# A decoder layer on one core: rests to VectorE, normalisations to ScalarE, and a step table per engine

## Chip, cores and metric

The kernel runs on one core of one Trainium2 chip. The metric is the device time of one execution in microseconds. Three executions of the kernel before took 1052.71, 1053.34 and 1053.67 us; the median, 1053.34, is its time.

## What is computed

One decoder layer on 2048 tokens (16 sequences of 128, width 256), in three parts, each followed by a residual and a layer normalisation:

```
x = layernorm(x + attention(x))          # lightning attention, 16 heads of 128, decay, rms norm, sigmoid gate
x = layernorm(x + wkv(key=x, value=ctx)) # a recurrence over time with running maximum, per channel
x = layernorm(x + ffn(x))                # 8 experts, 2 per token, plus 0.2 * one shared expert

# wkv, per step:   y = (A*p + E*v) / (A*q + E),   A, E = exp of differences to the running maximum
# ffn, per token:  two best of 8 softmax gates; position in the expert by a running count; capacity 320 per choice
#                  expert: gelu(x @ w1 + b1) @ w2 + b2 + gelu(x @ wd) @ wu      (hidden 1024, low rank 32)
#                  shared: the same form, on every token
```

## The kernel before

**Exactness.** Matrix products whose factors are split run three times: each factor is held as a leading part (float32r) and a rest (`lead` and `rest`, or `[0]` and `[1]`), and the products are lead x lead, lead x rest and rest x lead. A rest is one subtraction, `full - lead`. Who makes it (VectorE or GpSimd) is part of the kernel's layout.

**Stages.** Tokens go in four groups of 512 (`NG`, `GB` = 4 tiles of 128). In the attention, eight pairs of heads pass over each group (`pair`, 8 x 4 groups). While group g is in the attention, the *mixing* (wkv, normalisations, routing) of group g-1 is run in 29 `STEPS`, one at each of 4 places in each of the 8 pairs: the step at index i stands in pair i // 4 at place i % 4, on all engines. The last group's mixing has no attention to lie beside; it is spread over the shared expert's work, `late_steps(n)`, by the table `LATE` (unit number of each step).

**The middle layer** runs 12 blocks: four of the shared expert (one per group), then eight experts. A block has 9 units (`UNITS`); unit n is numbered through, n = 9 * block + u. Unit u = 0 is the low-rank product, u = 1 to 8 are eighths of the hidden layer. For each unit TensorE runs `up(n)` (6 matmuls, 12 for experts) into one of four PSUM banks, ScalarE runs `gelu(n)` twice (full and leading part), another engine makes the rest, and TensorE runs `down(n)` (12 matmuls, accumulating in `y_ps`) `LAG` = 3 units later. So before `down(n)` the rest of unit n must be there, and `gelu(n)` waits for the rest of unit n-4, as `full` has four buffers. In unit 7 of a block `down` only waits; unit 8 does both. When a block's last `down` is done, VectorE's `evac` adds the result to `y_all` (shared) or scales it (expert), and the next block's first `down` (the `y_ps` product with `wu_sb`, line 1059) waits for that. Unit 36 is the first expert's first unit.

**Who does what in the shared blocks.** Rests of units 1 to 8 (`hidden_rest`, line 678 `rest`) are on GpSimd, those of u = 0 on VectorE. GpSimd also makes the rests of the weights (`rest_w2(0, q)` in units 1, 3, 5, 7), fills `expert_out` with zeros (`fill_out`, units 9 to 16), scatters the rows of each group into the experts' lists by indirect DMA (`scatter`, 8 per group) and sends out the experts' results. All steps on an engine are in the order of its own program; a step that waits holds everything behind it on that engine.

**Mixing, in order.** `ms` root mean square; `sum1` residual; `stats1`, `x1` first normalisation; `key0/1` turned by TensorE; `top` a scan for the running maximum; `diff` to `exp_args_d` the arguments of the exponentials (first pair, then second pair); ScalarE's exponentials stand at the steps `keep_arg_d` and `new_terms`; `num`, `den` two scans; `den_kept` to `quot3` the quotient, with the reciprocal in four quarters of 256 columns on VectorE and the product with `mix` (128 x 1024) on GpSimd in `quot3`; `mix0/1` turned and added, with statistics; `x2` second normalisation into `row`; `x2T0/1` turned into `x2T_now`; `logits`, `choice`, `places` the routing. Both normalisations are on VectorE: (x - mean) * root, the root by GpSimd (`inverse_root`).

**x2 into the middle layer.** A group's x2, turned, is stored to memory and read back into `x2_stage` (`load_x2`, line 448; in the trace it has the name x_stage), split into `feed` by `split_x2(i)` on VectorE at the units in `SPLIT_AT` (before: 5, 14 and, for the last group, behind `logits`, unit 25). SyncE's queue, in order after the attention: w2 of the shared expert (two halves), wd, wu, b1, w1 of expert 0, w2 of expert 0 in two halves, each waiting for w2 rests of the shared expert, then `load_x2(2)`, then `load_rows(0)`.

**Rows of the experts.** `load_rows(e)` reads an expert's 640 rows; for e = 0 it waits for all scatters, for e > 0 for `meta_done` e (VectorE's `meta(e - 1)`, which reads targets and weights out of `rows_in`) and for expert e-1's last turn, as there is one buffer. `turn_slots(e, 0..2)` on TensorE, `copy_slots` on ScalarE and `split_slots` on VectorE bring them into `feed`; for e > 0 in units 2, 4 and 6 of the block before.

```
LATE = dict(ms=2, sum1=2, stats1=4, x1=4, key0=6, key1=6, top=6, diff=7, keep_arg=8, exp_args=9, keep_arg_d=10,
            exp_args_d=10, new_terms=11, num=12, den=13, den_kept=14, num_kept=15, num_new=16, quot1=17, quot2=18,
            quot3=19, mix0=21, mix1=21, x2=22, x2T0=24, x2T1=24, logits=25, choice=26, places=27)
```

Of the kernel before, what the change touches and what calls it, by code (L numbers as in the profile page):

```python
# [69 lines left out]
         "num_kept num_new quot1 quot2 quot3 mix0 mix1 x2 x2T0 x2T1 logits choice places").split()  # L70
# [34 lines left out]
def decoder_layer(nc, xT, x, ctxT, wp, wout, norm_w, slope, mix_w, mix_u, gate_w,  # L105
                  w1, b1, w2, wd, wu, out):
    ctx = ExitStack()
    with ctx:
# [119 lines left out]
        with ExitStack() as scope:  # L228
# [35 lines left out]
            "x_in_ld ctx_ld var_done rstd_done x1_done key_turned key_copied args_done exps_done quot_done "  # L264
# [3 lines left out]
            "w1_ld0 w1_ld1 wd_ld b1_ld w2_ld0 w2_ld1 wu_ld w1_lead w1_split wd_lead wd_split w2_lead w2_split x2_lead x2_split hid_rest hid_rest_e "  # L268
# [44 lines left out]
        USE, RESTS, counts = [], [], {"low_rest": 0, "hid_rest": 0, "hid_rest_e": 0}  # L313
        for n in range(NB * UNITS):
            at, u = divmod(n, UNITS)
            USE.append(len(RESTS))
            for _ in columns(at):
                name = "low_rest" if u == 0 else ("hid_rest_e" if is_expert(at) else "hid_rest")
                counts[name] += 1
                RESTS.append((name, counts[name]))  # L320
# [4 lines left out]

        def quarter(t, q):
            return t[:, q * QUARTER:(q + 1) * QUARTER]

        LATE = dict(ms=2, sum1=2, stats1=4, x1=4, key0=6, key1=6, top=6, diff=7, keep_arg=8, exp_args=9, keep_arg_d=10,
                    exp_args_d=10, new_terms=11, num=12, den=13, den_kept=14, num_kept=15, num_new=16, quot1=17, quot2=18,  # L330
                    quot3=19, mix0=21, mix1=21, x2=22, x2T0=24, x2T1=24, logits=25, choice=26, places=27)
        assert set(LATE) == set(STEPS)
        if LATE["places"] >= FIRST * UNITS:
            LATE["choice"], LATE["places"] = FIRST * UNITS - 1, FIRST * UNITS - 1

        def late_steps(n):
            return [AT[name] for name in STEPS if LATE[name] == n]

# [233 lines left out]
        def _(pool):  # L572
# [60 lines left out]
            def inverse_root(n, to, of):  # L633

                wait_apart(pool, s["var_done"], n, waits)
                g_.tensor_tensor(out=to, in0=of, in1=half[:, 0:GB], op=ALU.pow).then_inc(s["rstd_done"], 1)
# [21 lines left out]
            def mixing(m, at, first_batch=False, late=False):  # L658

                if at == AT["ms"]:  # L660
                    inverse_root(ROOTS * m + 1, rms[:], rms_var[:])
                if at in (AT["stats1"], AT["mix1"]):
                    inverse_root(ROOTS * m + (2 if at == AT["stats1"] else 3), rstd[:, 0:GB], var_eps[:, 0:GB])
                if at == AT["quot3"]:

                    wait_apart(pool, s["quot_done"], m + 1, waits)
# [1147 lines left out]
```

## Time and profile before

| what | value |
|---|---|
| median of three runs | 1053.34 us |
| the profiled execution: time, span | 1055.86 us, 1054.1 us |
| TensorE busy, share of the span | 964.7 us, 92% |
| VectorE, ScalarE, GpSimd busy | 673.5, 474.5, 530.5 us |
| chain that ended last: TensorE, VectorE, DMA, ScalarE | 74%, 15%, 3%, 2% |
| attention | 0 to 624 us |
| shared blocks with the last group's mixing (units 0 to 35) | 624 to 743 us |
| experts (units 36 to 107) | 743 to 1016 us |
| end: last sums, normalisation, store | 1016 to 1054 us |

The profile is one execution. PE is TensorE's matmuls (their ends are modelled and overlap, so times between starts are the better measure), PEld its weight loads, DVE VectorE, ACT ScalarE, POOL GpSimd, SP SyncE. "[5.27 <-DVE x L1368]" says that the engine stood idle for 5.27 us before the instruction, and that the last thing it waited for came from VectorE's line 1368. PEclk is the granted TensorE clock as a share of full speed, 2.4 GHz. What an engine waits for is inferred from semaphores; where it names several, it is the last.

### The profile page before, as it was taken

How to read it: one execution, taken by the hardware profiler on the slowest of the kernel's cores; microseconds unless marked ns; L12 is line 12 of the kernel's file. 1: busy time of each engine (PE TensorE's matmuls, PEld its weight loads, DVE VectorE, ACT ScalarE, POOL GpSimd, SP SyncE). 2: the span in 40 equal slices, each digit the busy share in tenths (PEclk: the TensorE clock that was granted, in tenths of full speed). 3: DMA queues.
4: the chain of work that ended last, by engine and by line, in shares of the span. 5: the costliest groups of instructions: out<-in, count | busy, mean ns of one | idle time of the engine just before them, and what ended most of it. 6: DMA issues, size and time to landing. Idle time of an engine off the chain costs nothing.

```text
span 1054.1 us, 18569 instructions
## 1 busy us (share of the span) xinstructions
PE 964.7 (92%) x6528; PEld 893.9 (85%) x6528; DVE 673.5 (64%) x1172; ACT 474.5 (45%) x881; POOL 530.5 (50%) x440
## 2 busy tenths in 40 slices
PE   5799999999999999999999998989699999999950
PEld 4699998987998988998878987878599999999950
DVE  3755545779766689666898667964345655666516
ACT  3454533342333342333443343735356665666523
POOL 5666663434323473322664346955535544455415
PEclk9899999999999999999999998999999999999985
DMA  7647667675355453556544531500224333333015
GB/s 226 234 150 230 218 239 229 196 237 181 111 189 161 156 182 113 166 158 213 182 146 126 187 132 37 199 27 31 81 99 138 97 116 122 104 105 108 18 56 200
DMA packets 87822, 155.48 MB, mean 147 GB/s; under 512 B 9118, under 2 KB 39106, under 8 KB 87746
## 3 DMA queue, kind: packets, MB, share of 16 engines
q1 hardware_dynamic: 81730, 136.48, 39.7%
q0 software_dynamic: 6016, 17.98, 4.8%
q8 instruction: 48, 0.79, 0.3%
q14 instruction: 28, 0.23, 0.1%
HBM read 111.81 MB, written 43.66 MB: 147 GB/s over the span
## 4 chain that ended last, share of the span: by engine, by line
PE 74%; DVE 15%; issue 3%; DMA 3%; ACT 2%; POOL 1%; SPq 0%; DVEq 0%; ACTq 0%; POOLq 0%
PE proj_ps L836 19%; PE y_ps L1044 11%; PE val_ps L848 8%; PE y_ps L883 7%; PE proj_ps L1037 7%; PE mixed_ps L870 5%; PE score_ps L860 4%; PE score_ps L1037 3%; PE mixed_ps L1037 3%; PE val_ps L1044 2%; PE turn_ps L897 2%; DVE pre L1387 1%; DVE gated L1352 1%; DVE den L1423 1%; DMA rows_in<-slot_rows 1%
## 5 line engine op out<-in xcount | busy, mean ns | idle before, releaser
L836 PE MATMUL proj_ps<-x,w_both 128*128 128x512 f32 x1152 | 298.0, 404 | 10.1 <-DVE x L1537 9.0
L836 PEld LDWEIGHTS proj_ps<-x,w_both 128*128 128x128 f32 x1152 | 210.9, 192 | 48.9 <-DVE x L1537 9.0
L697 POOL TENSOR_TENSOR sq_sum<-sq_sum,square 128x512 f32<-128x512 f32 x64 | 82.7, 1293 | 264.5 <-ACT square L1132 263.9
L678 POOL TENSOR_TENSOR w_p<-w_stage,w_p 128x512 fp32r<-128x512 f32 x72 | 102.8, 1440 | 111.0 <-ACT w_p L1160 76.3
L1044 PE MATMUL y_ps<-w_p,hid 128*128 128x256 f32 x1152 | 152.7, 284 | 1.1 <-POOL hid L678 1.1
L1044 PEld LDWEIGHTS y_ps<-w_p,hid 128*128 128x128 f32 x1152 | 148.2, 192 | 3.7 <-issue 1.5
L1650 DVE TENSOR_TENSOR hid<-full,hid 128x320 fp32r<-128x320 f32 x128 | 83.3, 661 | 92.2 <-ACT hid L1283 92.2
L1126 ACT ACTIVATE tanh_qk<-proj_ps 128x512 f32<-128x512 f32 x128 | 76.0, 597 | 108.2 <-PE proj_ps L836 108.2
L848 PE MATMUL val_ps<-w_both,x 128*128 128x256 f32 x768 | 105.7, 288 | 6.8 <-DVE v_sb L1334 6.8
L883 PE MATMUL y_ps<-wo_both,gated 128*128 128x256 f32 (+1 forms) x768 | 106.1, 288 | 3.3 <-POOL gated L700 3.3
L883 PEld LDWEIGHTS y_ps<-wo_both,gated 128*128 128x128 f32 x768 | 98.1, 190 | 8.6 <-POOL gated L700 5.0
L848 PEld LDWEIGHTS val_ps<-w_both,x 128*128 128x128 f32 x768 | 98.2, 194 | 8.3 <-DVE v_sb L1334 8.1
L700 POOL TENSOR_TENSOR gated<-gated_full,gated 128x512 fp32r<-128x512 f32 x64 | 97.1, 1517 | 8.4 <-DVE gated L1352 5.1
L1126 ACT ACTIVATE tanh_v<-val_ps 128x512 f32<-128x512 f32 x64 | 38.2, 598 | 135.8 <-PE val_ps L848 135.8
L1037 PE MATMUL proj_ps<-feed,w_p 128*128 128x320 f32 (+1 forms) x480 | 88.2, 331 | 0.0
L1334 DVE SCALAR_TENSOR_TENSOR v_sb<-tanh_v,val_ps 128x512 f32<-128x512 f32 x64 | 43.6, 681 | 68.1 <-ACT tanh_v L1126 67.7
L870 PEld LDWEIGHTS mixed_ps<-masked,v_sb 128*128 128x128 f32 x512 | 66.4, 192 | 18.3 <-DVE masked L1339 11.8
L870 PE MATMUL mixed_ps<-masked,v_sb 128*128 128x128 f32 x512 | 69.5, 279 | 8.8 <-DVE masked L1339 6.3
L1037 PEld LDWEIGHTS proj_ps<-feed,w_p 128*128 128x128 f32 x480 | 74.7, 190 | 3.3
L1334 DVE SCALAR_TENSOR_TENSOR q_sb<-tanh_qk,proj_ps 128x512 f32<-128x512 f32 x64 | 43.8, 685 | 42.4 <-ACT tanh_qk L1126 41.9
L1126 ACT ACTIVATE tanh_g<-proj_ps 128x512 f32<-128x512 f32 x64 | 38.2, 598 | 71.8 <-PE proj_ps L836 71.8
L860 PE MATMUL score_ps<-q_sb,k_sb 128*128 128x128 f32 x512 | 67.7, 275 | 0.2
(237 smaller groups left out, 1591.8 us busy)
## 6 DMA issues: line engine op xcount, KB each, us to landing
w_both<-w_parts SPq DMA_DIRECT2D x72, 512.0 KB, 4.5
w_stage<-in_w SPq DMA_DIRECT2D x36, 512.0 KB, 4.4
w_parts<-w_both SPq DMA_DIRECT2D x24, 512.0 KB, 4.8
w_both<-w_parts SPq DMA_DIRECT2D x48, 256.0 KB, 3.2
wo_both<-wo_parts SPq DMA_DIRECT2D x24, 512.0 KB, 5.3
w_stage<-in_wp SPq DMA_DIRECT2D x24, 256.0 KB, 4.8
slot_rows<-init_row POOLq DMA_DIRECT2D x8, 650.0 KB, 4.8
rows_in<-slot_rows SPq DMA_DIRECT2D x8, 650.0 KB, 4.2
```

Of the source, the lines that this page charges most:

```text
L678: g_.tensor_tensor(out=parts_[1], in0=whole, in1=parts_[0].bitcast(F32), op=ALU.subtract).then_inc(s[done], 1)
L700: g_.tensor_tensor(out=gated[r][1][:], in0=gated_full[:], in1=gated[r][0][:].bitcast(F32), op=ALU.subtract)\
L836: m = nc.tensor.matmul(proj_ps[bank][:], w_slot[i][:, a:a + HD], x_parts[g][k][:, c, :], start=(n == 0), stop=(n == len(products) - 1))
L848: m = nc.tensor.matmul(val_ps[:, b, :], x_parts[g][k][:, c, t:t + T], w_slot[i][:, a:a + 2 * HD], start=(n == 0), stop=(n == len(products) ...
L860: m = nc.tensor.matmul(score_ps[:, t], k_sb[r][:, t], q_sb[r][:, t], start=True, stop=True)
L870: m = nc.tensor.matmul(mixed_ps[:, t], v_sb[:, b, r * HD:(r + 1) * HD], masked[r][:, t], start=True, stop=True)
L883: m = nc.tensor.matmul(y_ps[:, b, :], gated[r][i][:, b * T:(b + 1) * T], w, start=False, stop=(last and i == 1), skip_group_check=True)
L1037: m = nc.tensor.matmul(to, lhs, feed[at % 2][k][:, c, cols], start=(j == 0), stop=(j == len(products) - 1))
L1044: m = nc.tensor.matmul(accs[j], hid[n % RING][i][:, j * P:(j + 1) * P], w2_p[k][:, f * C:(f + 1) * C], start=False, stop=(f == FC - 1 and ...
L1126: nc.scalar.activation(to, of, ACT.Tanh, scale=0.5).then_inc(s[done], 1)
L1334: v.scalar_tensor_tensor(out=to, in0=r, scalar=1.0, in1=ps, op0=ALU.add, op1=ALU.mult).then_inc(s[done], 1)
L1650: v.tensor_tensor(rest, full[k % 4][:, 0:cols.stop - cols.start], lead.bitcast(F32), ALU.subtract) .then_inc(s["hid_rest_e"], 1)
```

## The change

- The rests of units 1 to 8 in shared blocks go from GpSimd to VectorE, as they are for experts.
- Both normalisations of the mixing go from VectorE to ScalarE, in the form scale * x + shift. GpSimd makes the root and then the shift, with two further small operations.
- The product of `mix` with the reciprocal goes from GpSimd to VectorE, in quarters behind each reciprocal; there is a new step `quot0`, so that all later steps of the middle groups stand one place later.
- In the last group the table `LATE` has a column per engine. Both pairs of exponentials stand in unit 10.
- The scatters of the group before stand in unit 5 on GpSimd, all eight; those of the last group in unit 28, all eight.
- Shared blocks are evacuated one unit earlier in VectorE's order (u = 1); in front of the last shared block, TensorE runs the product due before the `up`.
- `split_x2` stands in units 5, 9 and 26; `meta(0)` right behind the first expert's splits; expert 1 is turned in units 3, 5, 7 of the block before it.

```diff
-STEPS = ("... num_kept num_new quot1 quot2 quot3 mix0 ...")
+STEPS = ("... num_kept num_new quot0 quot1 quot2 quot3 mix0 ...")
+        def turns_at(at, u):
+            if not is_expert(at + 1) or at + 1 == FIRST:
+                return None
+            e = BLOCKS[at + 1][1]
+            when = (3, 5, 7) if e == 1 else (2, 4, 6)
+            return (e, when.index(u)) if u in when else None
+        LATE = dict(
+            PE=dict(ms=2, key0=6, key1=6, mix0=23, mix1=23, x2T0=26, x2T1=26, logits=26, places=28),
+            ACT=dict(x1=5, key0=6, key1=6, keep_arg_d=10, new_terms=10, x2=25, x2T0=26, x2T1=26, logits=26),
+            DVE=dict(ms=2, sum1=3, stats1=4, top=6, diff=7, keep_arg=8, exp_args=8, keep_arg_d=9, exp_args_d=9, new_terms=10,
+                     num=10, den=11, den_kept=12, num_kept=13, num_new=14, quot0=15, quot1=17, quot2=19, quot3=20, mix0=23,
+                     mix1=23, logits=26, choice=26, places=27),
+            POOL=dict(ms=2, stats1=4, mix1=23, places=28))
...
 # GpSimd
+            def scale_and_shift(n, m, which):
+                links = 2 * (2 * m + which)
+                inverse_root(n, rstd[:, 0:GB], var_eps[:, 0:GB]).then_inc(s["shift_done"], 1)
+                wait_apart(pool, s["shift_done"], links + 1, waits)
+                g_.tensor_tensor(out=shift[:, 0:GB], in0=moments[:, :, 0], in1=rstd[:, 0:GB], op=ALU.mult).then_inc(s["shift_done"], 1)
+                wait_apart(pool, s["shift_done"], links + 2, waits)
+                g_.tensor_tensor(out=shift[:, 0:GB], in0=zero[:, 0:GB], in1=shift[:, 0:GB], op=ALU.subtract).then_inc(s["rstd_done"], 1)
-                if at == AT["quot3"]:
-                    wait_apart(pool, s["quot_done"], m + 1, waits)
-                    g_.tensor_tensor(out=mix[:], in0=mix[:], in1=keep_e[:], op=ALU.mult).then_inc(s["mix_done"], 1)
-                if u and not is_expert(at):
-                    hidden_rest(n)
+                if n == 5:
+                    wait_apart(pool, s["rows_done"], ONE + NG - 1, waits)
+                    for b in range(GB):
+                        for k in range(K):
+                            scatter(b, k)
...
 # TensorE
+                if BLOCKS[min(at, NB - 1)] == ("shared", NG - 1) and u == 0:
+                    down(downs)
+                    downs += 1
                 if n < NB * UNITS:
                     up(n)
...
 # ScalarE
+            def normalise(n, to, done):
+                act.wait_ge(s["rstd_done"], n)
+                for b in range(GB):
+                    i = nc.scalar.activation(to[:, b, 0:C], pre[:, b, :], ACT.Identity, scale=rstd[:, b:b + 1], bias=shift[:, b:b + 1])
+                i.then_inc(s[done], 1)
...
 # VectorE
-                        i = v.reciprocal(keep_e[:, part], keep_e[:, part])
+                        link(v.reciprocal(keep_e[:, part], keep_e[:, part]))
+                        i = v.tensor_tensor(mix[:, part], mix[:, part], keep_e[:, part], ALU.mult)
+            SPLIT_AT = {5: 1, 9: 2, 26: 3}
             for n in range(NB * UNITS):
                 if n == FIRST * UNITS:
                     for turn in range(TURNS):
                         split_slots(0, turn)
+                    meta(0)
                 if u == 0:
                     low_rest(n)
-                elif is_expert(at):
+                else:
                     hidden_rest(n)
-                if at and u == LAG - 1:
+                if at and u == (LAG - 1 if is_expert(at - 1) else LAG - 2):
                     evac(at - 1)
...
-                if n == FIRST * UNITS + 1:
-                    meta(0)
-                for step in late_steps(n):
+                for step in late_steps("DVE", n):
+                    if step == AT["choice"] and n in SPLIT_AT:
+                        split_x2(SPLIT_AT[n])
                     mixing(NG - 1, step, late=True)
```

## Rows read from the trace of the kernel before

**Rows 1.** Busy time by stages: us, then busy us (instructions) per engine, granted clock, DMA.
```profile
624.40:770.40 146.00, 123.47 (x759) 111.51 (x759) 87.85 (x146) 73.14 (x116) 91.93 (x75) 0.92 0.25 86
770.40:1000.00 229.60, 229.60 (x1750) 229.58 (x1749) 136.25 (x292) 143.25 (x315) 118.87 (x98) 1.00 0.30 98
```

**Rows 2.** TensorE's waits, 620 to 770 us: total, times, longest.
```profile
PE turn_ps L897 <- DMA rows_in<-slot_rows: 10.1, 2, 7.4
PE turn_ps L897 <- DVE x L1368: 5.3, 1, 5.3
PE y_ps L1059 <- DVE y_all L1633: 5.1, 2, 3.3
PE y_ps L1044 <- POOL hid L678: 1.1, 1, 1.1
```

**Rows 3.** TensorE's timeline: start, us, instruction, [idle before, what ended it].
```profile
646.53 1.09 PE L897 MATMUL turn_ps<-ident,x 128*128 128x128 f32 x4 [5.27 <-DVE x L1368]
...
648.12 2.49 PE L1037 MATMUL mixed_ps<-feed,w_p 128*128 128x512 f32 x6
...
651.88 1.55 PE L1037 MATMUL proj_ps<-feed,w_p 128*128 128x512 f32 x6
...
654.70 1.53 PE L1037 MATMUL proj_ps<-feed,wd_p 128*128 128x512 f32 x6
...
666.42 0.74 PE L1059 MATMUL y_ps<-wu_sb,low_sb 98*128 98x256 f32 x4 [1.74 <-DVE y_all L1633]
...
695.97 0.73 PE L1059 MATMUL y_ps<-wu_sb,low_sb 98*128 98x256 f32 x4 [3.34 <-DVE y_all L1633]
...
765.71 1.12 PE L897 MATMUL turn_ps<-ident,rows_in 128*128 128x128 f32 x4 [7.37 <-DMA rows_in<-slot_rows]
```

**Rows 4.** VectorE's timeline: the last instruction of meta(0).
```profile
760.90 0.44 DVE L1697 CAST target<-target_f 128x5 uint32<-128x5 f32 x1
```

**Rows 5.** Line 654, the scatters (ns min/median/max; landing); timelines of GpSimd and VectorE.
```profile
L654 POOL DMA_INDIRECT slot_rows<-row,slot_at x32: 967/1035/2888, 353.9 to 739.4; - x32
...
DMA to landing us min/median/max: 2.5/3.1/6.5
...
353.86 2.89 POOL L654 DMA_INDIRECT slot_rows<-row,slot_at  x1 [0.18 <-issue]
...
353.45 2.38 DVE L1398 TENSOR_TENSOR_SCAN top<-step_w,key 128x1024 f32<-128x1024 f32 x1
```

**Rows 6.** Timelines of VectorE, GpSimd (two) and ScalarE: normalisations and their small operations.
```profile
642.16 4.22 DVE L1368 TENSOR_SCALAR x<-pre,moments,rstd 128x256 f32<-128x256 f32 x4 [1.22 <-POOL rstd L636]
...
641.12 1.01 POOL L636 TENSOR_TENSOR rstd<-var_eps,half 128x4 f32<-128x4 f32 x1 [3.14 <-DVE var_eps L1362]
...
1036.24 0.20 POOL L815 TENSOR_TENSOR shift<-end_moments,rstd 128x4 f32<-128x4 f32 x1
...
1036.76 2.07 ACT L1321 ACTIVATE step_w<-ctx_sb,shift,rstd 128x256 f32<-128x256 f32 x4 [26.46 <-POOL shift L817]
```

**Rows 7.** Tile x_stage, 600 to 700 us: ns min/median/max, first and last start, landing.
```profile
L1605 DVE CAST feed<-x_stage x2: 680/1180/1680, 646.3 to 676.4; 128x1024 fp32r<-128x1024 f32 x2
L1607 DVE TENSOR_TENSOR feed<-x_stage,feed x2: 1226/2386/3545, 647.0 to 678.2; 128x1024 fp32r<-128x1024 f32 x2
...
DMA to landing us min/median/max: 5.0/5.5/5.9
```

**Rows 8.** VectorE's timeline: a rest, an evacuation; its groups by line: the reciprocals.
```profile
694.57 1.35 DVE L1633 SCALAR_TENSOR_TENSOR y_all<-y_ps,y_all 128x256 f32<-128x256 f32 x4
...
719.91 0.68 DVE L1643 TENSOR_TENSOR low_sb<-full,low_sb 32x512 fp32r<-32x512 f32 x1
...
L1437 DVE RECIPROCAL keep_e<-keep_e 128x256 f32<-128x256 f32 x16 | 27.7, 1739 | 0.0
```

**Rows 9.** VectorE's timeline: first and last of the places' thirteen instructions, third group.
```profile
613.74 0.22 DVE L1482 TENSOR_TENSOR picked<-onehot,turn_ps 128x64 f32<-128x64 f32 x1 [0.20 <-PE turn_ps L951]
...
615.48 0.17 DVE L1498 COPY row<-best 128x8 f32<-128x8 f32 x1
```

More of the change, by code:

```diff
@@ L324, in rested, with late_steps @@
             eng.wait_ge(s[RESTS[k][0]], RESTS[k][1])
+        def turns_at(at, u):
[4 more added lines that the diff above has]
+            return (e, when.index(u)) if u in when else None
         def quarter(t, q):
             return t[:, q * QUARTER:(q + 1) * QUARTER]
[L329 to L337, printed above, removed]
+        LATE = dict(
[5 more added lines that the diff above has]
+            POOL=dict(ms=2, stats1=4, mix1=23, places=28))
+        if FIRST * UNITS <= 28:
+            LATE["PE"]["places"] = LATE["POOL"]["places"] = FIRST * UNITS - 1
+            LATE["DVE"]["places"] = FIRST * UNITS - 1
+        def late_steps(engine, n):
+            return [AT[name] for name in STEPS if LATE[engine].get(name) == n]
         val_bank = val_ps[:].rearrange("p b c -> p (b c)")
@@ L737, in _ @@
             group(NG - 1, False, ahead=True)
-            def hidden_rest(n):
-                k = USE[n]
-                rest(k + 1, "gelu_done", [h[:, 0:GT] for h in hid[n % RING]], full[k % 4][:], "hid_rest")
             def send(e):
@@ L793, in _ @@
                                 scatter(b, k)
-                elif 0 <= sent < GB:
-                    if sent == 0:
-                        wait_apart(pool, s["rows_done"], ONE + NG, waits)
-                    for k in range(K):
-                        scatter(sent, k)
+                if n == 5:
[3 more added lines that the diff above has]
+                            scatter(b, k)
             if is_expert(NB - 1):
@@ L1095, in _ @@
             outs(NG * NP - 1, 1, True)
-            for step in late_steps(2):
+            for step in late_steps("PE", 2):
                 mixing(NG - 1, step, late=True)
@@ L1116, in _ @@
                     downs += 1
-                if is_expert(at + 1) and at + 1 > FIRST and u in (2, 4, 6):
-                    turn_slots(BLOCKS[at + 1][1], u // 2 - 1)
-                for step in late_steps(n):
+                if turns_at(at, u) is not None:
+                    turn_slots(*turns_at(at, u))
+                for step in late_steps("PE", n):
                     mixing(NG - 1, step, late=True)
@@ L1310, in _ @@
                 leads_of_weights(at, u)
-                if is_expert(at + 1) and at + 1 > FIRST and u in (2, 4, 6):
-                    copy_slots(BLOCKS[at + 1][1], u // 2 - 1)
-                for step in late_steps(n):
+                if turns_at(at, u) is not None:
+                    copy_slots(*turns_at(at, u))
+                for step in late_steps("ACT", n):
                     mixing(NG - 1, step, late=True)
@@ L1649, in hidden_rest @@
                     dve.wait_ge(s["gelu_done"], k + 1)
-                    v.tensor_tensor(rest, full[k % 4][:, 0:cols.stop - cols.start], lead.bitcast(F32), ALU.subtract)                     .then_inc(s["hid_rest_e"], 1)
+                    v.tensor_tensor(rest, full[k % 4][:, 0:cols.stop - cols.start], lead.bitcast(F32), ALU.subtract)                     .then_inc(s["hid_rest"], 1)
             def lead_w2(w, q):
```

62 lines of the change are left out of this document (25 added, 37 removed).

## Prediction, before the changed kernel was run

> **What bounds the kernel now.** I read the busy time by stages first. From 770 to 1000 us, through the experts, TensorE is busy 100% at full granted clock; in the 146 us before (the shared middle layer with the last group's mixing, then the first expert's start) it is busy 123.5 us at a mean clock of 0.92 [rows 1]. So what the change can give lies mostly between 624 and 770 us, and what is gained there reaches the end, because the experts behind it run without a gap. In that stretch TensorE's own waits name the causes [rows 2]: 10.1 us for the experts' rows from memory, 5.3 for x1, 5.1 for the evacuation into y_all, 1.1 for a rest on GpSimd; some 1.0 more stands in two smaller lines. TensorE's timeline places them [rows 3]: x1 before 646.5; evacuations before 666.4 (1.7) and 696.0 (3.3); the rows before 765.7 (7.4), and the other 2.7 before the first expert's first turn. It also shows the price of starting again on a slow clock: a unit lasts 2.82 us when warm (651.88 to 654.70), but after the wait for x1 one `up` takes 2.49 where the next takes 1.55, and the two turns before it 1.59. I count 1.75 us behind each long wait, an estimate from these: 0.94 for the `up` and 0.8 for the turns.
>
> **The change part by part.** I work in the profiled execution's own time (1055.86 us, its span 1054.1; the median of the runs shown, 1053.34, is 2.5 less) and subtract the gain from the median.
>
> *Expert 1's rows.* `meta(0)` moves from behind unit 37's rests to right behind the first expert's slot splits, and expert 1 is turned at units 3, 5 and 7 of its predecessor, no longer 2, 4 and 6. Before, the last of meta's instructions ends at 761.3 and TensorE starts 4.4 later, when the load has landed [rows 3, 4]. After, meta starts some 5 us behind the first expert's first turn, where its splits end (estimated from the two turns, the product and the copy between), and takes 2 to 3; with the load 12.4 us behind that turn. TensorE comes to its own need after the products still due (5.4 us), four `up`s of two halves (1.76 each) and a small one (0.6): 13 us. The 7.4 goes, and its cold start, with 0.6 in hand.
>
> *Expert 0's rows.* All eight scatters of the last group now come in one go when its places are known, not two per unit behind rests. A scatter takes 1.035 us in the median and lands 2.5 after its start at the earliest [rows 5]; eight at 1.5 with the pauses, 2.5 and a load of 4.4 make 18.9 us. Between the places (unit 28) and unit 36 TensorE has seven units of 2.82, 19.7 us. The 2.7 goes, and a cold start. The rest that cost 1.1 in the same stretch waited behind scatters in GpSimd's order; it is on VectorE now, idle there: gone.
>
> *Evacuations* move one unit earlier on VectorE, ahead of its mixing steps. Behind its last product TensorE has one `up`, about half of 2.82; the four evacuating instructions take 1.35 [rows 8], the first two of them before the product's second half is done. For block 1 the 3.3 goes with its cold start: VectorE waits there for the product. Block 0 is another matter.
>
> *The second split of x2* is placed at unit 9 (before: 14), ahead of unit 10's rest and of block 0's evacuation on the same queue. It waits for a load that SyncE issues only behind the load of w2's second half, and that one waits for w2's last rest on GpSimd (unit 7), which now stands behind the eight scatters of the group before (unit 5), so far spread over the mixing. In sum: x1's statistics end at 639.6, 1.3 before the normalisation's root at 640.9 (x1's start at 642.16 [rows 6] less root and hand-over), as sum1 has fewer rests beside it; root and two small operations on GpSimd take 1.0 + 2 x 0.28 (0.20 and a pause) and w2's third rest 1.3: 642.6. Eight scatters at 1.5: 654.6; the last rest 1.3; issue 0.4; a load that took 5.0 to 5.9 [rows 7], say 5.5. It now also meets the fills of expert_out, which no rests on GpSimd pace any more: I add 1 us. So it lands near 662.8; split 0.68 + 1.23 [rows 7], a rest 0.68, evacuation 1.35 and gaps, 4.6 in all: 667.4 against 666.4 before. Loss 1.0 at this point, although x1 comes some 2.9 earlier. Bounds: scatters at 1.3, a load of 5.0 and no meeting give 664.3 (gain 2.1); every scatter at the longest seen, 2.89 and its pause, gives 679.8 (loss 13.4). I take the value near the median.
>
> What a long scatter is the trace shows: the one at 353.86 takes 2.89 and stands under a scan with two inputs, 353.45 to 355.83 [rows 5]. The Trainium skill, page "SBUF — State Buffer", section "SBUF: two separate sides", says that a DMA issued from GpSimd can't get its descriptors written while VectorE runs a 2-port instruction; its section "Who interferes with whom" takes two-input operations for harmless to that. By that rule only casts and scalar operations could hold the scatters here and the sum would be about 1 us better; the row has a scan hold one for nearly 2 us, and I go by the row.
>
> *Normalisations on ScalarE.* Four of its instructions take 2.07 us, after 0.56 for the two small GpSimd operations, where VectorE had 4.2 beside rests [rows 6]. In the middle groups both lie beside gaps: nothing. In the last group the 5.3 us wait becomes some 2.4; that gain is already in the paragraph on x2.
>
> *Rests on VectorE.* 32 instructions of 0.68 [rows 8] come to it. GpSimd's go, and with them what they cost beside VectorE (the same split took 3.54 in one place and 1.23 in another [rows 7]). From 667.4 to the end of the quotients VectorE has two scans of 2.4, six products and sums of 1.23, four reciprocals of 1.74 [rows 8] with a multiplication of 0.4 each, ten rests and an evacuation: 4.8 + 7.4 + 8.6 + 6.8 + 1.4 = 29.0 us. TensorE has eleven units of 2.82 until it turns mix in unit 23, 31 us. So nobody waits: 0. If GpSimd's departure gave nothing back, six operations and four multiplications would cost some 9 more, 7 of them visible.
>
> *One place for the exponentials* saves ScalarE two table loads, and it isn't late: 0. It makes the rest of unit 11 wait some 6 us behind both pairs; that is due about as late, and is ready.
>
> *New waits at units 26 and 27.* Both turns of x2, their copies on ScalarE and the logits now stand in one unit: TensorE waits about 1.1 for the copy. Unit 27's `up` then waits for logits, peak (0.4) and split (0.68 + 1.23), with one product of 1.4 between: 1.2 with gaps. Together 2.3; at best 0.
>
> *Middle groups.* The longer step list moves the places from in front of the second values to behind the first gate. In the last pair of the third group no projection follows, so the mask behind the places is late: they take 1.9 us from 613.74 to 615.65 [rows 9], of which some is covered while the scores end. I take 1.5; bounds 0 and 1.9. In other pairs a projection of 2.8 covers it. GpSimd loses its multiplication of mix; VectorE gains four of 0.4 where it has slack: 0.
>
> **Sum.** 10.1 + 3.3 + 1.1 go, and three cold starts of 1.75 (5.3): 19.8. Against it 1.0 at 666, 2.3 and 1.5: net 15.0. The profiled execution would take 1040.9, the median **1038.3 us**. The 1.0 of smaller waits stays uncounted.
>
> **Rivals.**
> *The load of x2 isn't late.* Then 2.1 is gained at 666, not 1.0 lost, and the other new costs (3.8) are half hidden: 20.0, so 1033; with none of them and the smaller waits gone too 1030.4. For it: half of 32 scatters took 1.035 or less. Against: the fills.
> *Scatters held long.* At 2.3 to 3.0 each, 6 to 12 us more, the gain shrinks to 3 to 9: 1044 to 1050. For it: VectorE runs a scan and two-input operations in just these 12 us. Against: the median.
> *VectorE sets the pace.* If its operations keep the prices they had beside GpSimd, mix is 7 us late: 1045.
> *The rows stay late.* If meta or the last scatter uses up what is in hand, 2 to 9 us come back: 1040 to 1047.
> *Slower than before.* The split at unit 9 is the one place where a single wait can eat everything: 16.0 us are gained without it, so it decides once the evacuation is 18 us later than 666.4 (16.0 and what a measurement must show). For that the load must land at 680, and eight scatters take 29 us, 3.6 each with a pause, against a longest of 2.89. TensorE would show one wait of some 20 us before block 1's first `y_ps`.
>
> **How the numbers follow.** A measurement of this kernel tells 0.2% (2.1 us) from no change. Forecast 0.56 (its own range 1034 to 1043); load in time 0.19; scatters held 0.09; VectorE's pace 0.05; rows late 0.05; slower 0.04; no effect within 0.2% 0.02. Faster 0.94. The range leaves out the best end of the second case and the worst of the third: 1030.5 to 1046.
>
> **What would show it.** In the changed profile: no wait over 1 us for rows_in at expert 1; VectorE idle before the second x_stage split, ended by a DMA; TensorE's wait for y_all 3 to 5 us at block 1's start and none at block 2's; about 1 us each at units 26 and 27; the last mask of the attention 1.5 late; a mean clock of 0.97 or more from 670 to 750. The prediction is wrong if the x_stage load lands over 3 us from 663, if mix ends a long wait, or if waits in the attention grow by more than 2 us.

## The result, and the profile after

The changed kernel takes **1051.66 us** (median of 20 runs, 1047.95 to 1054.09) against 1053.95 us for the kernel before in the same rounds (20 runs): ratio 0.9975, 95% interval 0.9964 to 0.9986. By the medians that is 2.3 us faster, where 15.0 was forecast, and outside the range (1030.5 to 1046). The profiled execution took 1052.89 us, its span 1051.2 us (before: 1054.1). Of the ten executions of the third experiment below, one took 1222.86 us at a mean granted clock of 0.743, where the others took 1054.25 to 1060.15 at 0.965 to 0.968; it is left out of every comparison.

The gain of 2.9 us in span is a difference of two large numbers, and the two come from stages that lie one behind the other. First the stage on which the prediction spent its working: the busy time from the shared layer's first `up` to the first expert's first `y_ps` product (us, then busy us and instructions of PE, PEld, DVE, ACT, POOL; granted clock; DMA), then TensorE's waits from 624 to 780 us (total, times, longest), both of the changed kernel.

```profile
637.87:766.70 128.83, 119.52 (x753) 108.51 (x753) 87.77 (x170) 72.16 (x118) 44.80 (x44) 0.95 0.25 85
```

```profile
PE y_ps L1071 <- DVE y_all L1646: 4.8, 1, 4.8
PE turn_ps L909 <- ACT x L1154: 3.8, 1, 3.8
PE mixed_ps L882 <- DVE masked L1368: 2.5, 1, 2.5
PE turn_ps L953 <- ACT key L1181: 0.7, 1, 0.7
```

Beside [rows 1]: 128.8 us where it was 146.0, and the mean clock 0.95 where it was 0.92. Beside [rows 2]: the 10.1 us for the experts' rows and the 1.1 for GpSimd's rest are gone, x1 fell from 5.3 to 3.8, `y_all` from 5.1 (two waits) to 4.8 (one). From 770 to 1000 us TensorE is busy 100% as before. The two windows do not hold quite the same work: expert 1's first turn lies inside the window of [rows 1] and just behind the other. From the first `up` to the next block's first `y_ps`, where both kernels have done the same, it is 177.2 us before (624.36 to 801.57) and 160.7 after (637.87 to 798.58). So this stage gave 16.5 us.

But it starts later. Its first `up` stands at 637.87, where it stood at 624.36: the attention ahead of it is 13.5 us longer. The first turn of a group's mixing on TensorE marks the groups; in the changed kernel (TensorE's timeline):

```profile
171.22 0.95 PE L920 MATMUL turn_ps<-ones_f,sq_sum 128*128 128x1 f32 x8
...
327.59 0.95 PE L920 MATMUL turn_ps<-ones_f,sq_sum 128*128 128x1 f32 x8
...
483.92 0.95 PE L920 MATMUL turn_ps<-ones_f,sq_sum 128*128 128x1 f32 x8
...
643.62 0.95 PE L920 MATMUL turn_ps<-ones_f,sq_sum 128*128 128x1 f32 x8
```

The periods are 156.4, 156.3 and 159.7 us; before, the same marks stood at 172.41, 324.56, 476.66 and 629.90, periods of 152.2, 152.1 and 153.2. So 4.2, 4.2 and 6.5 us are lost, 14.9 together, of which 1.2 is made up for by the earlier first mark. TensorE's waits in the attention of the changed kernel (165 to 640 us) name two places:

```profile
PE mixed_ps L882 <- DVE masked L1368: 8.6, 7, 2.5
PE turn_ps L909 <- DVE mix L1456: 6.6, 3, 2.4
PE val_ps L860 <- DVE v_sb L1363: 3.4, 5, 1.4
PE y_ps L895 <- POOL gated L719: 2.7, 3, 0.9
```

Before, the list had 6.3 for the masks, 3.1 for `v_sb`, 2.7 for `gated`, and no wait for mix. The new one is 6.6 us, one per middle group. Its first instance, TensorE's timeline and then VectorE's:

```profile
271.69 1.62 PE L848 MATMUL proj_ps<-x,w_both 128*128 128x512 f32 x6
273.15 1.05 PE L872 MATMUL score_ps<-q_sb,k_sb 128*128 128x128 f32 x8
276.32 0.93 PE L909 MATMUL turn_ps<-ident,mix 128*128 128x128 f32 x4 [2.12 <-DVE mix L1456]
276.90 4.38 PE L848 MATMUL proj_ps<-x,w_both 128*128 128x512 f32 x12
```

```profile
273.38 0.68 DVE L1381 SCALAR_TENSOR_TENSOR gated<-tanh_g,mixed_ps 128x512 fp32r<-128x512 f32 x1
273.98 1.75 DVE L1455 RECIPROCAL keep_e<-keep_e 128x256 f32<-128x256 f32 x1
275.75 0.42 DVE L1456 TENSOR_TENSOR mix<-mix,keep_e 128x256 f32<-128x256 f32 x1
276.10 0.68 DVE L1368 SCALAR_TENSOR_TENSOR masked<-score_ps,decay 128x512 f32<-128x512 f32 x1
```

The step list has one name more, `quot0`, and every step behind it moves by one place: `quot3` from place 0 of pair 5 to place 1, the first turn of mix from place 1 to place 2. At place 1 VectorE comes to the last quotient behind the first gate (`gated`, L1381), at 273.98. On TensorE, place 2 stands right behind the second scores and ahead of the next pair's projections, so the turn waits for a quotient that is made only now, and twelve projections queue behind it. They then run at a lower clock: TensorE stood idle for 2.12 us, and between 276.3 and 281.2 us the granted clock is 0.65, a mean over its two levels (1.2 and 2.4 GHz). The twelve take 4.38 us; before, the same twelve took 2.99 at 1.00.

In the third group's last pair the places' small instructions stand, as forecast, ahead of the last mask. TensorE's timeline there:

```profile
634.12 1.38 PE L882 MATMUL mixed_ps<-masked,v_sb 128*128 128x128 f32 x8 [2.54 <-DVE masked L1368]
635.16 2.91 PE L895 MATMUL y_ps<-wo_both,gated 128*128 128x256 f32 x12
637.87 1.77 PE L1049 MATMUL proj_ps<-feed,wd_p 128*128 128x512 f32 x6
```

The wait is 2.54 (before 0.78), and the twelve products behind it take 2.91 on a slow clock (0.50 from 635.1 to 637.9, the lower level; before, 1.67).

### The profile page after: what moved, and what is told of

The parts are those of the page before. It is cut to its first block, busy times and chain, and to the rows that moved or that the text cites. A ratio compares the mean times of both kernels' runs of the same rounds, so it can differ in the third digit from the quotient of the medians.

```text
span 1051.2 us, 18584 instructions
## 1 busy us (share of the span) xinstructions
PE 964.9 (92%) x6524; PEld 892.8 (85%) x6528; DVE 669.2 (64%) x1188; ACT 487.6 (46%) x911; POOL 481.3 (46%) x420
## 4 chain that ended last, share of the span: by engine, by line
PE 76%; DVE 13%; issue 3%; DMA 2%; ACT 2%; POOL 2%; SPq 1%; DVEq 0%; ACTq 0%; POOLq 0%
PE proj_ps L848 19%; PE y_ps L1056 12%; PE val_ps L860 8%; PE proj_ps L1049 8%; PE y_ps L895 7%; PE mixed_ps L882 5%; PE mixed_ps L1049 4%; PE score_ps L1049 4%; PE score_ps L872 3%; PE val_ps L1056 2%; PE turn_ps L909 2%; DVE gated L1381 1%; DVE pre L1409 1%; ACT square L1148 1%; DVE gated_full L1381 1%
## 5 line engine op out<-in xcount | busy, mean ns | idle before, releaser
L1663 DVE TENSOR_TENSOR hid<-full,hid 128x320 fp32r<-128x320 f32 (+1 forms) x160 | 109.9, 698 | 108.6 <-ACT hid L1312 108.3
L1056 PE MATMUL y_ps<-w_p,hid 128*128 128x256 f32 x1152 | 153.2, 285 | 0.0
L882 PEld LDWEIGHTS mixed_ps<-masked,v_sb 128*128 128x128 f32 x512 | 65.8, 191 | 21.2 <-DVE masked L1368 14.9
```

The source lines that it names most:

```text
L882: m = nc.tensor.matmul(mixed_ps[:, t], v_sb[:, b, r * HD:(r + 1) * HD], masked[r][:, t], start=True, stop=True)
L1056: m = nc.tensor.matmul(accs[j], hid[n % RING][i][:, j * P:(j + 1) * P], w2_p[k][:, f * C:(f + 1) * C], start=False, stop=(f == FC - 1 and ...
L1663: v.tensor_tensor(rest, full[k % 4][:, 0:cols.stop - cols.start], lead.bitcast(F32), ALU.subtract) .then_inc(s["hid_rest"], 1)
```

## The experiments

Theory A: the moved places of the middle groups cost the 13.5 us. Rivals: the normalisations on ScalarE, or VectorE's new multiplications, cost it whatever the places; or the shared layer's gain hangs on the later start. All ratios are to the kernel before in the same rounds, and can differ from the quotient of two medians in the last digits; the changed kernel itself stands at 0.9975.

**All places back.** In the middle groups the first quarter's reciprocal goes to `num_kept`, its multiplication into `quot1`'s; `quot0` moves to the list's end, where only the last group uses it by name.

```diff
-          "num_kept num_new quot0 quot1 quot2 quot3 mix0 mix1 x2 x2T0 x2T1 logits choice places").split()
+          "num_kept num_new quot1 quot2 quot3 mix0 mix1 x2 x2T0 x2T1 logits choice places quot0").split()
...
+                first = AT["quot0"] if late else AT["num_kept"]
+                for n, when in enumerate((first, AT["quot1"], AT["quot2"], AT["quot3"])):
...
+                        if not late and n == 0:
+                            continue
+                        if not late and n == 1:
+                            part = slice(0, GL // 2)
```

> The changed kernel, with the middle groups' mixing steps back at the places they have in the kernel before: the first quarter of the quotients has no place of its own there (its reciprocal is taken with the kept numerator, its multiplication together with the second quarter's), so that the last quotient stands at pair 5 place 0, the first turn of mix at place 1, choice and places at pair 6 place 3 and pair 7 place 0. Normalisations stay on ScalarE, the multiplications by the reciprocals on VectorE, the last group and the shared layer as in the changed kernel. Theory A (the shifted places cost the attention its 13.5 us): the periods of the middle groups go back from 156.4, 156.3 and 159.7 to about 152 to 153 us, the first unit of the shared layer starts near 624.5, the shared layer keeps its 129 us, and the time is about 1038 us (1036 to 1041), ratio to the kernel before near 0.985. Theory B (ScalarE's normalisations or VectorE's multiplications in the middle groups cost it, whatever the places): periods stay at 155 to 159 us, time 1047 to 1052. Theory C (the shared layer's gain was only there because the attention ended differently): periods recover, but the stretch from first unit to first expert grows back towards 140 us, time 1045 or more.

Measured: 1041.13 us, ratio 0.9882 [0.9858, 0.9907]. TensorE's timeline at the same place of the first middle group, and the third group's end:

```profile
273.24 1.05 PE L872 MATMUL score_ps<-q_sb,k_sb 128*128 128x128 f32 x8
274.34 0.66 PE L909 MATMUL turn_ps<-ident,mix 128*128 128x128 f32 x4
274.75 3.00 PE L848 MATMUL proj_ps<-x,w_both 128*128 128x512 f32 x12
...
622.21 1.16 PE L882 MATMUL mixed_ps<-masked,v_sb 128*128 128x128 f32 x8 [0.78 <-DVE masked L1368]
623.12 1.68 PE L895 MATMUL y_ps<-wo_both,gated 128*128 128x256 f32 x12
624.64 1.53 PE L1049 MATMUL proj_ps<-feed,wd_p 128*128 128x512 f32 x6
```

No wait stands at the turn (here the second of the two; the first went at 271.41), the twelve projections take 3.00, the last mask 0.78 as before, and the shared layer starts at 624.64. Periods are 152.7, 152.7 and 154.2. The median is 10.5 us less than the changed kernel's (9.8 by the ratios), the span 11.7, with VectorE's multiplications and ScalarE's normalisations in place: both rivals on the attention fall. The periods keep 0.6, 0.6 and 1.0 over those of before, beside somewhat longer waits for masks (6.8 in all; 6.3) and `v_sb` (3.4; 3.1). Of the 13.2 us won ahead of the shared layer 1.5 are lost again later, 0.7 of it between the starts of blocks 1 and 2 (27.1 us; in the changed kernel 26.4). That is part of why the time is just above theory A's range (1041.13; 1036 to 1041); it is far from the 140 us of theory C.

**Only the quotients and turns back.** As above, with an empty step ahead of `x2`, so that choice and places stay where the changed kernel has them.

```diff
-          "num_kept num_new quot1 quot2 quot3 mix0 mix1 x2 x2T0 x2T1 logits choice places quot0").split()
+          "num_kept num_new quot1 quot2 quot3 mix0 mix1 gap x2 x2T0 x2T1 logits choice places quot0").split()
```

> As the run before this one, but with an empty step in front of x2's normalisation, so that only the quotients and the two turns of mix are back at their old places; x2, logits, choice and places stand where the changed kernel has them. It splits the loss. Theory A: TensorE's wait at the first turn of mix (2.1 to 2.4 us and a slow projection behind it, in each middle group) is gone, but in the last pair of the third group the last mask still waits behind the places: periods about 152.5, 152.5 and 156, time about 1041 us (1039 to 1044), that is 3 us above the run with all places back. Theory B': the places behind the first gate cost every group, not only the last: periods about 154 each, time 1043 to 1047, and little of it at the turn of mix.

Measured: 1044.67 us, ratio 0.9912 [0.9882, 0.9943]; periods 153.0, 153.0, 157.4. The time is just above theory A's range, the loss is split as theory A has it. By periods, the places of quotients and turns cost the changed kernel 3.3, 3.4 and 2.3 us, 9.0 together (in its third group no slow clock follows the wait: the twelve projections take 3.01), and choice and places 3.8, of which 3.2 in the third group, where the last pair has no projections behind it. The rival that every group pays for the places is left with 0.3 a group.

**Normalisations back on VectorE in the middle groups**, at the changed kernel's places.

```diff
-                if at == AT["x1"]:
+                if at == AT["x1"] and late:
                     normalise(ROOTS * m + 2, x1, "x1_done")
...
+                if not late and at in (AT["x1"], AT["x2"]):
+                    for b in range(GB):
+                        i = v.tensor_scalar((row if w else x1)[:, b, 0:C], pre[:, b, :], moments[:, b, 0:1], rstd[:, b:b + 1],
+                                            ALU.subtract, ALU.mult)
```

> The changed kernel with its own places everywhere, but both normalisations of the middle groups back on VectorE (subtract and multiply from the moments, as in the kernel before); GpSimd's two small operations for the shift go with them there. The last group stays on ScalarE. Theory A (places alone): no gain; VectorE gets 8 instructions of some 0.5 to 0.6 us per group, so 1051 to 1055 us, periods of 156 or more. Theory B (the normalisations on ScalarE cost the attention): periods fall to about 152 to 154, time 1040 to 1046.

Measured: 1055.66 us (median of nine), ratio 1.0023 [1.0008, 1.0037], 0.5% above the changed kernel. The wait for mix stays (6.3 in all), and nothing is won: ScalarE's normalisations did not cost the attention its 13.5 us. That they spare it anything isn't shown either. The periods are 156.2, 160.9 and 159.4, against 156.4, 156.3 and 159.7, so in two groups of three VectorE's normalisations cost nothing. In the other, `val_ps <- v_sb` has the one new wait, 3.10 at 331.69 (6.4 in all; 3.4), behind a pause of VectorE (its timeline):

```profile
330.94 0.69 DVE L1366 SCALAR_TENSOR_TENSOR v_sb<-tanh_v,val_ps 128x512 f32<-128x512 f32 x1 [7.27 <-issue]
```

"issue" says that the engine waited for nothing that the profile shows; no other trace here has one of over 0.8 us on VectorE between 160 and 1035 us. This execution (1059.48) is 3.8 us slower than the median, so the trace doesn't tell where the 4.0 us of the medians lie.

**Scatters behind w2's last rest** (unit 7, no longer 5), on top of all places back.

```diff
-                if n == 5:
+                if n == 7:
 
                     wait_apart(pool, s["rows_done"], ONE + NG - 1, waits)
```

> The first run of this set (all middle places back) with one thing more: the eight scatters of the third group stand behind GpSimd's last rest of w2 (unit 7), no longer ahead of it (unit 5), so that SyncE gets to issue the second load of x2 some 10 us earlier. Theory A (that load is what makes block 0's evacuation late): VectorE no longer idles in front of the second split of x2, TensorE's wait of 4.8 us at the start of block 1 and the slow clock behind it go; 4 to 6 us less than the first run, about 1033 us (1031 to 1035). Theory D (the evacuation is late anyway, as the split meets the scatters and fills of expert_out, or VectorE's own work is the bound): 0 to 1.5 us less, 1036.5 to 1038.

Measured: 1033.11 us, ratio 0.9801 [0.9776, 0.9825]. TensorE's timeline at block 1's start, with all places back and then with the scatters later too:

```profile
669.37 1.22 PE L1071 MATMUL y_ps<-wu_sb,low_sb 98*128 98x256 f32 x4 [4.68 <-DVE y_all L1651]
670.38 2.76 PE L1049 MATMUL proj_ps<-feed,w_p 128*128 128x512 f32 x6
```

```profile
665.85 0.74 PE L1071 MATMUL y_ps<-wu_sb,low_sb 98*128 98x256 f32 x4 [1.25 <-DVE y_all L1651]
666.43 1.54 PE L1049 MATMUL proj_ps<-feed,w_p 128*128 128x512 f32 x6
```

The load of x2 is issued at 646.0 in place of 659.2 and no VectorE idle stands before the split any more. The wait falls by 3.4, and with it goes the slow stretch: up to block 2's first `y_ps` it is 27.1 us from the one line, 24.5 from the other. The 6.0 us of these two are nearly all of the span's 6.3; theory A holds, with a gain of 8.0 by the medians where 4 to 6 were expected. What is left of the wait, 1.25, is VectorE's: it is busy from 655.4 to the evacuation.

**Expert 1's rows late again**, on top of that.

```diff
-            when = (3, 5, 7) if e == 1 else (2, 4, 6)
+            when = (2, 4, 6)
...
-                    meta(0)
                 if u == 0:
...
+                if n == FIRST * UNITS + 1:
+                    meta(0)
```

> The kernel of the run before (places of the middle groups back, scatters behind w2's last rest), with one part of the change undone: the copies of expert 0's meta rows stand behind the rests of the first expert's second unit again, and expert 1 is turned at units 2, 4 and 6 of its predecessor. It tests the largest term of the prediction's sum (the 7.4 us wait for expert 1's rows and its slow start, counted as 9 together). Theory A: TensorE waits again 5 to 8 us for rows_in at expert 1, and the time is 7 to 10 us above the run before, 1040 to 1043 us. Rival: the load is early anyway now that the scatters and rests stand elsewhere; a wait under 2 us and 1033 to 1036 us.

Measured: 1042.11 us, ratio 0.9886 [0.9869, 0.9902], 9.0 us above the run it is built on. TensorE's timeline:

```profile
753.96 1.12 PE L909 MATMUL turn_ps<-ident,rows_in 128*128 128x128 f32 x4 [7.78 <-DMA rows_in<-slot_rows]
```

The wait of [rows 3] is back with nearly its old length (7.78; 7.37), and it and its slow start cost about what the sum had for them (7.4 + 1.75).

**Evacuations one unit later again**, on the same base.

```diff
-                if at and u == (LAG - 1 if is_expert(at - 1) else LAG - 2):
+                if at and u == LAG - 1:
                     evac(at - 1)
```

> The kernel of run four (places back, scatters later), with the evacuations of the shared blocks one unit later on VectorE again, behind that unit's mixing steps, as in the kernel before. Theory A (the 3.3 us wait at block 2's start and its slow start were due to this place): TensorE waits 2.5 to 4 us for y_all at block 2's start and no less than now at block 1's; 3 to 6 us above run four, 1036 to 1039 us. Rival: VectorE, with rests of 0.7 us in place of GpSimd's and one unit earlier in its mixing, reaches the evacuation in time either way; within 1 us of run four.

Measured: 1045.81 us, ratio 0.9921 [0.9905, 0.9938], 12.7 us more, twice what was expected, and not where. TensorE's timeline:

```profile
671.00 1.23 PE L1071 MATMUL y_ps<-wu_sb,low_sb 98*128 98x256 f32 x4 [5.59 <-DVE y_all L1651]
...
698.46 0.74 PE L1071 MATMUL y_ps<-wu_sb,low_sb 98*128 98x256 f32 x4 [0.52 <-DVE y_all L1651]
...
759.05 0.74 PE L1071 MATMUL y_ps<-wu_sb,low_sb 98*128 98x256 f32 x4 [2.70 <-DVE y_all L1651]
```

At block 2's start, for which the expectation had 2.5 to 4, the late evacuation costs 0.52. At block 1's the wait is 5.59 where it was 1.25 (a scan of 2.29 now stands in front of it on VectorE), and 2.70 at the one behind the last shared block, a wait that the list of before doesn't show at all: there TensorE stood waiting for rows in that stretch. Of the span's 10.9 us, 7.4 lie between the first `up` and block 2's first `y_ps`, the slow clock behind the wait included, and 3.1 behind the last shared block.

**Two tries to go on from here.** First x1's turns, copies and scan one unit later in the last group:

```diff
-            PE=dict(ms=2, key0=6, key1=6, mix0=23, mix1=23, x2T0=26, x2T1=26, logits=26, places=28),
-            ACT=dict(x1=5, key0=6, key1=6, keep_arg_d=10, new_terms=10, x2=25, x2T0=26, x2T1=26, logits=26),
-            DVE=dict(ms=2, sum1=3, stats1=4, top=6, diff=7, keep_arg=8, exp_args=8, keep_arg_d=9, exp_args_d=9, new_terms=10,
+            PE=dict(ms=2, key0=7, key1=7, mix0=23, mix1=23, x2T0=26, x2T1=26, logits=26, places=28),
+            ACT=dict(x1=5, key0=7, key1=7, keep_arg_d=10, new_terms=10, x2=25, x2T0=26, x2T1=26, logits=26),
+            DVE=dict(ms=2, sum1=3, stats1=4, top=7, diff=7, keep_arg=8, exp_args=8, keep_arg_d=9, exp_args_d=9, new_terms=10,
```

> The kernel of run four, with the two turns of x1 on TensorE, their copies on ScalarE and the first scan on VectorE one unit later in the last group (unit 7, before: 6). It asks whether the 3.7 us for which TensorE waits for x1 is a matter of the place alone, as the wait for the quotients was. Theory A: x1 is ready 1 us after the turn's new place, so a wait under 1.5 us is left, the slow clock behind it goes too, and nothing later notices, as the quotients have 2 us or more in hand: 3 to 5 us less, about 1029 us (1028 to 1031). Rival: the scan and what hangs on it then meet the second split of x2 and block 0's evacuation on VectorE, whose wait of 1.2 us grows to 3 or 4, or the mixture is late at unit 23: 1032 to 1036 us.

Measured: 1035.77 us, ratio 0.9827 [0.9811, 0.9844], in the rival's range; its interval overlaps that of the run it is built on, so it isn't shown to be slower than that. The wait for x1 falls from 3.75 to 0.93, and 3.81 us now stand at `y_all` (before this edit 1.25), as the rival has it. Then the second pair of the exponentials' arguments behind block 0's evacuation, alone and together with the later turns:

```diff
-            ACT=dict(x1=5, key0=6, key1=6, keep_arg_d=10, new_terms=10, x2=25, x2T0=26, x2T1=26, logits=26),
-            DVE=dict(ms=2, sum1=3, stats1=4, top=6, diff=7, keep_arg=8, exp_args=8, keep_arg_d=9, exp_args_d=9, new_terms=10,
+            ACT=dict(x1=5, key0=6, key1=6, keep_arg_d=10, new_terms=11, x2=25, x2T0=26, x2T1=26, logits=26),
+            DVE=dict(ms=2, sum1=3, stats1=4, top=6, diff=7, keep_arg=8, exp_args=8, keep_arg_d=10, exp_args_d=10, new_terms=10,
```

> The kernel of run four with the second pair of the exponentials' arguments (about 2.9 us on VectorE) moved from unit 9 to unit 10, behind block 0's evacuation, and ScalarE's second pair of exponentials from unit 10 to unit 11 in the last group. In run four the load lands long before its use, and VectorE is busy without a gap from 655.4 to the evacuation. Theory A (VectorE's own work ahead of the evacuation is what is left of that wait): the evacuation comes some 2.9 us earlier, the 1.2 us go, 1 to 3 us less than run four, about 1031 us. Rival: ScalarE's exponentials, split over two units again, pay two more table loads of 1.3 us ahead of a unit's activations, and TensorE waits for those: 1033 to 1036 us.

> The two moves together: x1's turns and first scan at unit 7, the second pair of arguments behind block 0's evacuation. Theory A: run seven lost its gain of 2.8 us at x1 to the wait for the evacuation, which grew from 1.2 to 3.8 us as the scan came into the way; with 2.9 us of work taken from ahead of it that wait falls to about 1 us and the gain stays: 1029 to 1031 us. Rival: the mixture is then late at unit 23, as the quotients start later, or the table loads show: 1033 us or more.

Measured: 1034.69 us, ratio 0.9817 [0.9795, 0.984], alone, in its rival's range, and 1032.56 us, ratio 0.9786 [0.9766, 0.9806], together, between the two expected ranges. Alone, the wait at `y_all` is gone, and another has come, as the rival said; TensorE's and ScalarE's timelines of the run with the arguments alone:

```profile
668.13 1.70 PE L1056 MATMUL y_ps<-w_p,hid 128*128 128x256 f32 x12 [1.34 <-DVE hid L1668]
```

```profile
663.72 1.28 ACT L1176 ACT_TABLE_LOAD   x1
...
667.04 1.28 ACT L1311 ACT_TABLE_LOAD   x1
668.34 0.69 ACT L1311 ACTIVATE full<-proj_ps,b_sb 128x512 f32<-128x512 f32 x1
```

Exponentials in two places again load the table twice more, 1.28 us each, ahead of a unit's activations. Together, the listed waits from 620 to 780 us add up to 5.3 us (1.9 for a rest, 1.0 for `y_all`, 0.9 for x1, 0.7 for the turned x2, and the last mask's 0.8) and the granted clock from 624 to 680 us is 1.00. The version with both and the one with the scatters alone have overlapping intervals; either beats both kernels, by about 2% the kernel before.

Not tried: the rests back on GpSimd alone (their place in its order has changed too much for a single edit).

## Why the prediction was wrong, step by step

**The step that failed is "Middle groups"**, and in it the sentences "In other pairs a projection of 2.8 covers it" and "VectorE gains four of 0.4 where it has slack: 0". The prediction followed the longer step list only to choice and places, the steps at its end. The list moves the quotients and the turns of mix as well, and there it isn't the length of a multiplication that counts but what place means on two engines: place 1 on VectorE lies behind the gate, place 2 on TensorE ahead of the projections. The projection of 2.8 that the prediction counted on as cover stands behind the waiting instruction in the same queue. The experiments have it so: with the multiplications left on VectorE and only the places back, no wait for mix is left.

The Trainium skill, page "PSUM — Partial Sum Buffer", section "Engine vs sequencer instructions", has matmuls start and complete in program order; the row at 276.32 agrees, with a projection that needed nothing of mix 2.12 us late behind the turn.

Term by term: 0 for the middle groups was 9.0, the difference of the periods in the second experiment. 1.5 for the last pair was 3.2: the places' instructions took 2.7 us (630.73 to 633.47), not 1.9, as one addition of 128x16 took 1.02 where it took 0.17 before; the wait grew by 1.8, from 0.78 to 2.54, and the products behind it took 1.2 more on the slow clock. The bounds of the last pair (0 and 1.9) left that clock out, and there were no bounds at all on the middle groups.

**"Normalisations on ScalarE ... In the middle groups both lie beside gaps: nothing"** is not contradicted: put back on VectorE at the changed kernel's places they cost nothing in two groups of three, and the loss in the other is a pause that the profile doesn't explain.

**Expert 1's rows**: right, with its price; taken back they cost 9.0 where 7.4 and 1.75 were counted.

**Expert 0's rows**: the 2.7 are gone as forecast; no run took this part back alone.

**Evacuations**: the number came, the reason only half. Block 2's 3.3 went, yet the place accounts for only 0.5 of it there; what took the rest (the rests and mixing steps stand elsewhere on VectorE too) no run tells apart. The place's worth, 12.7 us, lies at block 1 and behind the last shared block, the second of which the sum didn't have. Perhaps the gain on the rows would have uncovered that wait; no run has the one without the other.

**The second split of x2**: forecast, a load landing near 662.8 and a TensorE wait of 3 to 5 us. It landed at 678.0, which is 664.5 counted from the old start of the stage, and the wait was 4.83. VectorE's and GpSimd's timelines in the changed kernel:

```profile
678.03 0.69 DVE L1618 CAST feed<-x_stage 128x1024 fp32r<-128x1024 f32 x1 [2.89 <-DMA x_stage<-x2T_dram]
```

```profile
659.21 0.97 POOL L676 DMA_INDIRECT slot_rows<-row,slot_at  x1 [0.30 <-issue]
660.48 0.97 POOL L676 DMA_INDIRECT slot_rows<-row,slot_at  x1 [0.30 <-issue]
661.76 2.60 POOL L676 DMA_INDIRECT slot_rows<-row,slot_at  x1 [0.30 <-issue]
664.66 1.09 POOL L676 DMA_INDIRECT slot_rows<-row,slot_at  x1 [0.30 <-issue]
```

The eight scatters took 12.0 us where 12 were counted, one of them held as in [rows 5], under a scan of VectorE from 661.29 to 663.58; the load took 6.4, with the fills beside it (5.4 in the run that issues it ahead of them). The mechanism was right and the loss was small against the kernel before; against what that place can give, the scatters' order cost 8.0 us by the medians (6.3 in the traces), which the prediction saw as 1.0 because it compared with 666.4 only.

**x1**: 3.75 where 2.4 was expected. The root was to come 1.3 us earlier; it starts at 653.76, which is 640.25 from the old start of the stage, 0.9 before the 641.12 of [rows 6]. Root, multiplication and subtraction on GpSimd took 1.28, 0.88 and 0.20 with pauses of 0.18, against the 1.0 and twice 0.28 read from [rows 6]; the multiplication took over four times as long as the row that it was priced by. ScalarE's 2.07 came to the hundredth.

**VectorE's pace**: right; no wait for mix in the last group. **Units 26 and 27**: 0.7 and no second wait, where 2.3 were counted, with slow logits (2.19) behind it.

So the sum without the attention's 1.5 was 16.5 for the stage, and 16.5 came, but by luck: its misses cancel. From the first `up` to block 1's first `y_ps` the changed kernel lost 2.0 (forecast 1.0), from there to block 2's it gained 3.2 (forecast 5.05, with a slow start), to block 3's it gained 0.6 (forecast a loss of 2.3), and behind that 14.8 (forecast 14.7).

The forecast's own list of what would prove it wrong named waits in the attention that grow by over 2 us: they grew by 9.2 (2.3 masks, 6.6 mix, 0.3 `v_sb`), and the attention by 13.5 us, the slow clock included. Of its signs, the mean clock of 0.97 from 670 to 750 didn't come either: 0.94, and 0.96 counted from the later start of the stage.

## What to carry to other kernels

When a list of steps drives several engines by index, an added name moves every later step on every engine, in every loop that reads the list. Write out for each moved step what now stands ahead of it and behind it on its own engine; a wait is covered only by work that stands ahead of the waiting instruction in that queue, never by what is behind it. And price a wait of TensorE with the slow clock that may follow: here 2.1 us of wait cost 3.3 in two groups, and 2.4 us cost 2.3 in the third, where the clock stayed up.

## What the runs showed of the hardware

An indirect scatter that starts while a two-input operation of VectorE runs can be held: it took 2.60 us under the scan of 2.29 in the changed kernel, and in the run with later scatters 2.69 under the scan from 647.95 to 650.24 and 1.78 at 655.67 under a subtraction of 1.22 that starts at 655.38, where undisturbed ones take 0.97. One that was already running when such a subtraction began was hardly held: 1.09 at 664.66 (subtraction at 664.83) and 1.23 at 667.33 (at 667.64) in the changed kernel. The Trainium skill, page "SBUF — State Buffer", section "Who interferes with whom", has two-input instructions contend with GpSimd's reads, and infers that the writing of descriptors is spared. The rows fit the first if it is a read of the scatter that is held, and speak against the inference if it is the writing; which of the two is held no run here shows.

The clock does not follow every wait: behind waits of 2.12 us for mix the granted clock fell to 0.65 (276.3 to 281.2) and twelve projections took 4.38 us, behind one of 2.40 in the third group it was 1.00 from 592.2 to 597 and the same twelve took 3.01. What decides between the two is open.
